# A four-image state-space and attention kernel: order of the first loads, four sets of output pieces, products on GpSimd

## The chip, the cores and the metric

The kernel is one launch on one core of a Trainium2 chip. The metric is device time in microseconds (us) of one execution. Engine names in the profile: PE is TensorE (PEld its weight loads), DVE is VectorE, ACT is ScalarE, POOL is GpSimd, SP is SyncE; a "q" behind the name (SPq, ACTq) marks what the engine's queue issues, its DMAs above all.

## The reference

Two layers act on four images `x` of 192 channels and 64 x 64 pixels (4096 positions), all in float32.

```
x = x + L0(_gn(x))      # group norm, in_proj, depthwise conv1d, SiLU, x_proj, dt_proj, softplus,
                        # a selective scan with 16 states, a 3x3 depthwise filter, out_proj, proj_out
x = x + L1(_gn(x))      # group norm, 1x1 and 3x3 depthwise convolution to q, k, v (192 channels each),
                        # l2-normalised attention in 4 heads over 4096 x 4096 positions, w_proj
h[t] = exp(delta[t] * A) * h[t-1] + delta[t] * u[t] * B[t];   y[t] = sum over n of h[t, n] * C[t, n]
out  = softmax(q_hat . k_hat * temperature) @ v ;   out = w_proj @ out + b_proj
```

## The kernel before, in words

Every image goes through four phases, each with its own barrier at the end: the layer-0 projections (`layer0_project`, names l0pre), the scan (`scan_and_attend`, names mix), the end of layer 0 (`layer0_finish`, names l0post) and the projections of layer 1 (`layer1_project`, names l1pre). Attention of an image is cut into 16 units (a head and 1024 queries), each of 32 steps, and is spread over the phases of the next image: 12 units in its scan, 2 in its l0post, 2 in its l1pre. So image 0 has a scan without attention, images 1 to 3 have all phases with attention (three passes of one loop), and image 3's attention runs by itself at the end (`scan=False`), followed by `layer1_finish`.

**The scan.** 192 steps `s`; a step is one of 4 groups `q` of states and one of two halves `e` of 64 channels, so steps 0 and 1 are (q 0, e 0) and (q 0, e 1), steps 2 and 3 have q 1. For each step ACT computes the decay `mix_da` (L925, `decay`), DVE the inflow `mix_ps_dbu` (L968, `inflow`) and the recurrence `mix_h` (L984, `recur`), POOL the product with C `mix_hc` (L952), and for each pair of steps PE sums over the states (L901, `add_states`). `load_rep(sp, i)` loads the repeated rows of delta and du of both halves, four DMAs of 512 KB; `load_bc(sp, j, q)` loads B and C of one q, two DMAs of 512 KB. The attention runs on PE and ACT in between: `scores` (L643) makes two 512-column halves of S, ACT takes the exponential into `mix_p` (L675), `weigh` (L656) multiplies with v. PE's list is one list: all of step g of the attention, and one `add_states` behind every fourth g. ACT's list begins with the loads of units 0 and 1 (`att.load(act, i)`: k, q and v of the head, seven DMAs, then four DMAs of q), three decays, and then for each g its share of the decays and one exponential. `decay(1)` waits for the half e 1 of `mix_rep`, `inflow(0)` for the half e 0 and for B and C of q 0. SP issues the scan's loads in a written order.

**The projections of layer 1.** Six blocks j of 96 channels: 0 and 1 are q, 2 and 3 are k, 4 and 5 are v. PE projects a block (L1352), ACT writes it padded (L1416), DVE filters it with nine taps in two halves (L1507 and L1510, `convolve`; blocks 1 to 4 take tap by tap both halves, block 5 one half after the other). For q and k, ACT and PE compute the lengths of the columns, which go to memory and come back turned (`length`, loaded by SP at L1296); DVE inverts them inside `convolve(j + 1)` (`invert`, L1534 and L1538, behind tap 3), SP stores the inverses and loads them broadcast (`inv_b`, L1304), and DVE normalises and splits the block (`normalize`, L1544, L1550, L1555), whose parts SP stores at L1309.

In the loop's three passes this phase also finishes the image before: `out = w_proj @ (o / den) + b_proj + x1`, in 8 pieces of 512 columns. SP, behind block 2's stores, waits for the attention's last results (`att.end`), loads the denominators (L1314), DVE inverts them behind tap 2 of block 4 (L1521), SP stores the inverses (L1317) and loads pieces 0 and 1 (`load_piece`: o, x1 and four broadcasts of the inverse denominators, L1277, L1279, L1284); ahead of piece 1 it waits for `tile_done` of the last projection. There are two sets of tiles for pieces. DVE multiplies a piece (L1529, `scale`) behind every second tap of block 5, PE multiplies with `w_proj` and adds x1 (L1388, L1390, `finish`), ACT adds the bias (L1477), SP stores the result (L1326) and then loads piece i + 2. PE's and ACT's list at the end is `tail`: eight transposes of v's first block, pieces 0 to 3, four transposes of the second, pieces 4 to 7, four transposes. ACT then stores v (L1469), and the phase ends when that store has landed.

## Time and profile before

| | |
|---|---|
| median of 3 runs | 7286.68 us (7281.19 to 7288.34) |
| profiled execution, its own time | 7284.87 us |
| its span, first to last instruction | 7283.0 us |
| PE busy | 5488.5 us, 75% |
| DVE busy | 5266.5 us, 72% |
| ACT busy | 4008.4 us, 55% |
| POOL busy | 1822.0 us, 25% |
| mean granted TensorE clock | 0.841 of full speed |

Busy shares are averages over phases with different limits. Around the span the execution has 1.87 us more (7284.87 less 7283.0). What ends a phase is read from the rows of that phase: a timeline row gives the start, the length, the engine, the line, the operation with its tiles, and in brackets how long the engine had been idle and what released it.

### The profile page before, as it was taken

The page shows a single profiled execution, that of the slowest core. Times are in us where ns is not written, and L with a number is a line of the kernel's source. Part 1 is how long each engine was busy: PE and PEld are TensorE (multiplying, and loading weights), DVE is VectorE, ACT ScalarE, POOL GpSimd, SP SyncE. Part 2 cuts the span into 40 slices and gives each one's busy share as a digit, 9 for nine tenths or more (in the row PEclk, how much of TensorE's full clock was granted, in tenths as well). Part 3 has the DMA queues.
Part 4 walks back from the last instruction along what each step waited for, and adds up shares of the span by engine and source line. Part 5 has one row for each costly group of instructions (what it writes and reads, how often), then busy time and mean ns, then how long its engine had stood idle before and what let it go on. Part 6 is the DMA issues. An engine that isn't in the chain of part 4 may idle for free. (4 is left out here: it accounts for less than half of the span.)

```text
span 7283.0 us, 89357 instructions
## 1 busy us (share of the span) xinstructions
PE 5488.5 (75%) x35084; PEld 2240.3 (31%) x35084; DVE 5266.5 (72%) x3726; ACT 4008.4 (55%) x3892; POOL 1822.0 (25%) x820
## 2 busy tenths in 40 slices
PE   6322215456999988667999898667999898679997
PEld 2000002122333333222333333222333233237764
DVE  6799988976999888767999878767999779600001
ACT  3322211226888745336888645236888645267774
POOL 0365630001555500002555400003555400000000
PEclk8555557667999998777999999777999899789998
DMA  3433330224333232434333222434333322422223
GB/s 103 156 107 110 101 116 20 64 100 176 125 116 119 81 104 51 105 121 168 127 109 126 89 89 54 113 116 165 121 120 121 121 65 45 119 39 38 35 37 76
DMA packets 220564, 722.55 MB, mean 99 GB/s; under 512 B 43660, under 2 KB 51288, under 8 KB 194872
## 3 DMA queue, kind: packets, MB, share of 16 engines
q1 hardware_dynamic: 207984, 656.88, 30.1%
q10 hardware_dynamic: 12136, 59.74, 2.6%
q8 instruction: 280, 4.59, 0.3%
q14 instruction: 164, 1.34, 0.1%
HBM read 507.29 MB, written 209.19 MB: 98 GB/s over the span
## 5 line engine op out<-in xcount | busy, mean ns | idle before, releaser
L952 POOL TENSOR_TENSOR mix_hc<-mix_h,mix_bc 128x1024 f32<-128x1024 f32 x768 | 1810.7, 2358 | 3348.8 <-DVE mix_ps_dbu L968 3330.1
L675 ACT ACTIVATE mix_p<-mix_ps_s,keep_temp 128x1024 f32<-128x1024 f32 x1664 | 1997.9, 1201 | 587.6 <-PE mix_ps_s L643 354.2
L984 DVE TENSOR_TENSOR_SCAN mix_h<-mix_da,mix_carry,mix_ps_dbu 128x1024 f32<-128x1024 f32 x768 | 1801.9, 2346 | 125.9 <-ACT mix_da L925 48.2
L643 PE MATMUL mix_ps_s<-mix_q,mix_k 96*64 96x512 f16 x9216 | 1199.9, 382 | 101.2 <-DMA mix_v<-scratch_v 101.2
L656 PE MATMUL mix_ps_o<-mix_p,mix_v 128*64 128x512 f32 x4608 | 1185.0, 593 | 12.4 <-ACT mix_o L699 12.4
L925 ACT ACTIVATE mix_da<-mix_rep,keep_a 128x1024 f32<-128x1024 f32 x768 | 875.3, 1140 | 542.8 <-DVE mix_h L984 513.2
L968 DVE TENSOR_TENSOR mix_ps_dbu<-mix_rep,mix_bc 128x1024 f32<-128x1024 f32 x768 | 947.5, 1234 | 163.4 <-DMA mix_bc<-scratch_bc 77.4
L901 PE MATMUL mix_ps_y<-mix_hc,keep_sel 128*32 128x512 f32 x3072 | 493.4, 720 | 599.7 <-POOL mix_hc L952 599.7
L1510 DVE SCALAR_TENSOR_TENSOR l1pre_qkv<-l1pre_pad,keep_dw,l1pre_qkv 96x2048 f32<-96x2048 f32 x384 | 880.6, 2339 | 3.7
L643 PEld LDWEIGHTS mix_ps_s<-mix_q,mix_k 96*64 96x64 f16 x9216 | 496.7, 109 | 1108.1 <-issue 517.9
L758 PE MATMUL mix_ps_o<-mix_p,mix_v 64*64 64x512 f32 x4096 | 646.8, 594 | 5.0 <-issue 5.0
L767 DVE COPY mix_o<-mix_ps_o 113x512 f32<-113x512 f32 x16 | 11.1, 691 | 832.5 <-PE mix_ps_o L758 832.5
L744 PE MATMUL mix_ps_s<-mix_q,mix_k 64*64 64x512 f16 x6144 | 565.6, 380 | 56.0 <-DMA mix_v<-scratch_v 46.2
L1171 DVE SCALAR_TENSOR_TENSOR l0post_acc<-l0post_pad,keep_le,l0post_acc 128x1024 f32<-128x1024 f32 (+1 forms) x448 | 476.8, 1123 | 2.3
L367 PE MATMUL l0pre_ps_ps<-l0pre_x,l0pre_in_proj 96*128 96x512 f32 x768 | 394.5, 678 | 101.5 <-ACT l0pre_z_silu L426 73.4
L1352 PE MATMUL l1pre_ps_ps<-between_x,l1pre_w_qkv 96*96 96x512 f32 x768 | 396.7, 671 | 25.1 <-DVE between_x L1489 25.1
L744 PEld LDWEIGHTS mix_ps_s<-mix_q,mix_k 64*64 64x64 f16 x6144 | 322.0, 108 | 268.9 <-issue 86.0
L656 PEld LDWEIGHTS mix_ps_o<-mix_p,mix_v 128*64 128x64 f32 x4608 | 322.6, 137 | 230.8 <-ACT mix_p L675 30.0
L901 PEld LDWEIGHTS mix_ps_y<-mix_hc,keep_sel 128*32 128x32 f32 x3072 | 64.7, 116 | 999.5 <-POOL mix_hc L952 864.7
L675 ACT ACTIVATE l0post_p<-l0post_ps_s,keep_temp 128x1024 f32<-128x1024 f32 x192 | 231.2, 1204 | 209.5 <-PE l0post_ps_s L643 209.3
L1416 ACT ACTIVATE l1pre_pad<-l1pre_ps_ps,keep_dw 96x512 f32<-96x512 f32 x192 | 131.5, 685 | 285.1 <-PE l1pre_ps_ps L1352 276.4
L1107 PE MATMUL l0post_ps_ps<-l0post_acc,keep_w_out 128*96 128x512 f32 x384 | 184.7, 618 | 123.5 <-DVE l0post_acc L1171 123.5
(163 smaller groups left out, 4589.9 us busy)
## 6 DMA issues: line engine op xcount, KB each, us to landing
mix_rep<-scratch_delta SPq DMA_DIRECT2D x192, 512.0 KB, 6.1
mix_rep<-scratch_du SPq DMA_DIRECT2D x192, 512.0 KB, 6.9
mix_bc<-scratch_bc SPq DMA_DIRECT2D x128, 512.0 KB, 5.5
scratch_u<-l0pre_u_conv SPq DMA_DIRECT2D x12, 2048.0 KB, 6.3
scratch_z<-l0pre_z_silu ACTq DMA_DIRECT2D x24, 1024.0 KB, 5.2
mix_u<-scratch_u SPq DMA_DIRECT2D x192, 128.0 KB, 3.0
scratch_y<-mix_y SPq DMA_DIRECT2D x192, 128.0 KB, 2.4
l0post_y_in<-scratch_y SPq DMA_DIRECT2D x24, 1024.0 KB, 6.5
```

Source lines behind the costliest of these rows:

```text
L643: mm = pe.matmul(self.s_ps[keys * 64:(keys + 1) * 64, g % self.s_bufs, cols], self.k[:, kv, t * 128 + keys * 64:t * 128 + (keys + 1) * 64] ...
L656: mm = pe.matmul(self.o_ps[half * VROW:(half + 1) * VROW, i % self.o_bufs, :], self.v[:, kv, t, :], self.p[:, g % 3, half * BANK:(half + 1 ...
L675: act.activation(self.p[:, g % 3, :], self.s_ps[:, g % self.s_bufs, :], ACT.Exp, bias=self.keep["temp"][:, 1, h:h + 1], scale=self.keep["t ...
L744: mm = pe.matmul(self.s_ps[keys * 64:(keys + 1) * 64, g % self.s_bufs, half * BANK:(half + 1) * BANK], self.k[half * 64:(half + 1) * 64, k ...
L758: mm = pe.matmul(self.o_ps[half * VROW:(half + 1) * VROW, i % self.o_bufs, keys, :], self.v[keys * 64:(keys + 1) * 64, kv, t, :], self.p[k ...
L901: mm = pe.matmul(y_ps[strip:strip + GC, :], keep["sel"][:, :], hc[:, (2 * k + e) % RC, half * BANK:(half + 1) * BANK], start=(q == 0), sto ...
L925: act.activation(da[:, s % RD, :], rep[:, i % 2, e, 0, :], ACT.Exp, scale=keep["a"][:, col:col + 1]).then_inc(da_ready, 1)
L952: pool.tensor_tensor(hc[:, s % RC, :], h[:, s % RH, :], bc[:, q, 1, :], ALU.mult).then_inc(hc_ready, 1)
L968: dve.tensor_tensor(dbu[:, :], rep[:, i % 2, e, 1, :], bc[:, q, 0, :], ALU.mult).then_inc(dbu_ready, 1)
L984: dve.tensor_tensor_scan(h[:, s % RH, :], da[:, s % RD, :], dbu[:, :], carry[:, col:col + 1], ALU.mult, ALU.add).then_inc(h_ready, 1)
L1171: ins = dve.scalar_tensor_tensor(dst, src, w, dst, ALU.mult, ALU.add)
L1510: ins = dve.scalar_tensor_tensor(dst, src, w, dst, ALU.mult, ALU.add)
```

## The change

In the scan: SP loads the half e 0 of `mix_rep` first, then B and C of q 0, then the half e 1, then B and C of q 1 to 3, u, and only then the second group's `mix_rep`. ACT loads only unit 0 ahead of its first decays; unit 1 (four DMAs) is loaded at attention step g = 4.

In the projections of layer 1: there are four sets of tiles for pieces in place of two (the third lies in `inv_b`, the fourth in `pad`), with waits ahead of the first load into each. The denominators go through `len_rows` and are loaded behind the length of block 3; DVE inverts them behind tap 7 of block 4; their inverses and piece 0 are handled between block 3's `inv_b` load and its stores, pieces 1 to 3 behind these stores, and piece i + 4 behind the store of piece i. POOL multiplies the pieces; DVE does not.

```diff
-                    load_rep(sp, 0)
+                    load_rep(sp, 0, range(0, 1))
                     load_bc(sp, 0, 0)
-                    load_bc(sp, 0, 1)
+                    load_rep(sp, 0, range(1, 2))
+                    for q in range(1, NQ4):
+                        load_bc(sp, 0, q)
+                    load_u(sp, 0)
                     load_rep(sp, 1)
-                    load_bc(sp, 0, 2)
-                    load_bc(sp, 0, 3)
-                    load_u(sp, 0)
...
-                for i in range(min(2, NU)):
+                for i in range(min(1 if scan else 2, NU)):
                     att.load(act, i)
...
                 for g in range(NG):
+                    if scan and g == KT // 8 and NU > 1:
+                        att.load(act, 1)
...
+        FIN = 4
-            den = inv_b[:, 0:HEADS * L // 128]
+            den = len_rows[:, 0:HEADS * L // 128]
...
-            cols, sem = slice(i * BANK, (i + 1) * BANK), fin_in[i % 2]
+            cols, sem, f = slice(i * BANK, (i + 1) * BANK), fin_in[i % FIN], i % FIN
+            if i == 1:
+                sp.wait_ge(tile_done, NQKV)
+            if i == 2:
+                sp.wait_ge(unit, 2 * NQK)
+            if i == 3:
+                sp.wait_ge(conv, NB - 1)
+            if i >= FIN:
+                sp.wait_ge(tile_done, tail_tile["finish", i - FIN, NCB - 1] + 1)
...
                     sp.wait_ge(len_stored, 64 * (j + 1))
                     sp.dma_start(length[:, :], flat(dram["len"])).then_inc(len_in, 16)
+                    if j == NQK - 1 and units:
+                        att.end(sp)
+                        sp.dma_start(den[:, :], dram["den"]...).then_inc(den_in, 16)
...
+                    if j == NQK - 1 and units:
+                        sp.wait_ge(den_inv, 1)
+                        sp.dma_start(dram["rden"]..., den[:, :]).then_inc(den_stored, 16)
+                        sp.wait_ge(den_stored, 16)
+                        load_piece(sp, 0)
                     dst = dram["q" if j < NCB else "k"]...
...
-                    if j == NQK - 2 and units:
-                        att.end(sp)
-                        (den load, wait, rden store, wait, pieces 0 and 1)
+                for i in range(1, FIN if units else 1):
+                    load_piece(sp, i)
...
-                    if i + 2 < PIECES:
-                        load_piece(sp, i + 2)
+                    if i + FIN < PIECES:
+                        load_piece(sp, i + FIN)
...
             def _(pool):
+                for i in range(PIECES):
+                    f = i % FIN
+                    pool.wait_ge(fin_in[f], 16 * (2 + HEADS) * (i // FIN + 1))
+                    pool.tensor_tensor(fin_o[f], fin_o[f], fin_r[f], ALU.mult).then_inc(scaled, 1)
...
-                        if half == 1 and k == 2 and j == NB - 2 and units:
+                        if half == 1 and k == 7 and j == NB - 2 and units:
                             dve.wait_ge(den_in, 16)
                             dve.reciprocal(den[:, :], den[:, :]).then_inc(den_inv, 1)
-                        if j == NB - 1 and k % 2 == 1:
-                            scale(half * 4 + k // 2)
```

## Rows read from the trace of the kernel before

**Rows 1.** One stretch of a scan: length, busy us by engine, granted clock 1.00, DMA.

```profile
3381.00:4145.00 764.00, 759.81 (x5284) 283.57 (x5282) 694.33 (x448) 638.86 (x577) 444.31 (x188) 1.00 0.35 114
```

**Rows 2.** Who waited for whom, 2960 to 3130 us (total, times, longest).

```profile
DVE l1pre_length L1534 <- DMA l1pre_length<-scratch_len: 24.6, 1, 24.6
DVE l1pre_p L1529 <- DMA l1pre_p<-scratch_rden: 19.4, 3, 7.7
```

**Rows 3.** Timeline around block 4's taps: SP, ACT, DVE; the last row two passes later.

```profile
2985.13 0.95 DVE L1521 RECIPROCAL l1pre_inv_b<-l1pre_inv_b 128x128 f32<-128x128 f32 x1 [1.53 <-DMA l1pre_inv_b<-scratch_den]
...
2987.81 0.35 SPq L1277 DMA_DIRECT2D l1pre_p<-scratch_o  x1
...
2992.32 1.00 ACTq L1445 DMA_DIRECT2D scratch_len<-l1pre_len_rows  x2
...
3008.59 1.83 SPq L1284 DMA_DIRECT2D l1pre_v<-scratch_rden  x4
3010.47 0.42 SPq L1296 DMA_DIRECT2D l1pre_length<-scratch_len  x1
3015.09 0.19 DVE L1534 TENSOR_SCALAR l1pre_length<-l1pre_length 128x64 f32<-128x64 f32 x1 [24.58 <-DMA l1pre_length<-scratch_len]
...
3015.79 22.61 DVE L1510 SCALAR_TENSOR_TENSOR l1pre_qkv<-l1pre_pad,keep_dw,l1pre_qkv 96x2048 f32<-96x2048 f32 x10
...
6257.54 0.20 DVE L1534 TENSOR_SCALAR l1pre_length<-l1pre_length 128x64 f32<-128x64 f32 x1 [24.34 <-DMA l1pre_length<-scratch_len]
```

**Rows 4.** Timeline, the same length load one block earlier, and its first user.

```profile
2932.83 1.32 ACTq L1445 DMA_DIRECT2D scratch_len<-l1pre_len_rows  x2
...
2935.83 0.35 SPq L1296 DMA_DIRECT2D l1pre_length<-scratch_len  x1
...
2937.52 0.19 DVE L1534 TENSOR_SCALAR l1pre_length<-l1pre_length 128x64 f32<-128x64 f32 x1 [5.07 <-DMA l1pre_length<-scratch_len]
```

**Rows 5.** Timeline, the tail of image 1's l1pre: DVE, PE, ACT, the next phase.

```profile
3049.52 1.34 DVE L1507 TENSOR_SCALAR l1pre_qkv<-l1pre_pad,keep_dw 96x2048 f32<-96x2048 f32 x1
...
3054.43 3.73 PE L1388 MATMUL l1pre_ps_ps<-l1pre_p,keep_w_proj 96*96 96x512 f32 x4 [9.79 <-DVE l1pre_p L1529]
...
3115.71 2.34 DVE L1510 SCALAR_TENSOR_TENSOR l1pre_qkv<-l1pre_pad,keep_dw,l1pre_qkv 96x2048 f32<-96x2048 f32 x1
...
3117.78 1.88 PE L1388 MATMUL l1pre_ps_ps<-l1pre_v,keep_w_proj 96*96 96x512 f32 x4
3122.93 0.49 PE L1378 MATMUL l1pre_ps_ps<-keep_ident,l1pre_qkv 96*128 96x96 f32 x4
...
3126.36 0.40 ACTq L1469 DMA_DIRECT2D scratch_v<-l1pre_vt  x1
```

**Rows 6.** Groups of instructions by line and form, whole execution (busy, mean ns, idle before).

```profile
L952 POOL TENSOR_TENSOR mix_hc<-mix_h,mix_bc 128x1024 f32<-128x1024 f32 x768 | 1810.7, 2358 | 3348.8 <-DVE mix_ps_dbu L968 3330.1 <-PE mix_ps_y L901 12.9 <-issue 5.7
L984 DVE TENSOR_TENSOR_SCAN mix_h<-mix_da,mix_carry,mix_ps_dbu 128x1024 f32<-128x1024 f32 x768 | 1801.9, 2346 | 125.9 <-ACT mix_da L925 48.2 <-DVE mix_carry L974 31.8 <-DVE mix_ps_dbu L968 7.1
L1529 DVE TENSOR_TENSOR l1pre_p<-l1pre_p 96x1024 f32<-96x1024 f32 x12 | 14.6, 1220 | 57.0 <-DMA l1pre_p<-scratch_rden 57.0
```

**Rows 7.** Timeline, the start of image 1's scan with attention.

```profile
1738.61 2.46 ACTq L613 DMA_DIRECT2D mix_q<-scratch_q  x4
...
1751.06 2.19 ACT L925 ACTIVATE mix_da<-mix_rep,keep_a 128x1024 f32<-128x1024 f32 x2 [5.28 <-DMA mix_rep<-scratch_du]
1752.85 4.61 PE L643 MATMUL mix_ps_s<-mix_q,mix_k 96*64 96x512 f16 x24 [33.64 <-DMA mix_v<-scratch_v]
1754.81 1.20 ACT L675 ACTIVATE mix_p<-mix_ps_s,keep_temp 128x1024 f32<-128x1024 f32 x1 [1.56 <-PE mix_ps_s L643]
...
1756.82 1.23 DVE L968 TENSOR_TENSOR mix_ps_dbu<-mix_rep,mix_bc 128x1024 f32<-128x1024 f32 x1 [22.34 <-DMA mix_bc<-scratch_bc]
1768.20 1.06 PE L901 MATMUL mix_ps_y<-mix_hc,keep_sel 128*32 128x512 f32 x8 [1.21 <-POOL mix_hc L952]
```

**Rows 8.** Timeline, the start of image 0's scan, which has no attention.

```profile
252.89 4.26 ACT L925 ACTIVATE mix_da<-mix_rep,keep_a 128x1024 f32<-128x1024 f32 x4 [1.71 <-DMA mix_rep<-scratch_du]
...
255.52 1.23 DVE L968 TENSOR_TENSOR mix_ps_dbu<-mix_rep,mix_bc 128x1024 f32<-128x1024 f32 x1 [11.21 <-DMA mix_bc<-scratch_bc]
```

42 lines of the change are left out of this document (18 added, 24 removed).

## The prediction

> **What bounds the kernel now.** I read the page's engine shares first: PE 75% and DVE 72% busy say that no engine bounds the whole, so each phase that the change touches is read by itself.
>
> In the scans with attention the busy time by stretch shows PE busy 759.8 of 764 us at full clock, DVE 694 and ACT 639 [rows 1]. PE bounds them. Whatever lets PE begin its attention later lengthens them one for one; an earlier DVE gains nothing. Image 0's scan has no attention; there DVE starts when B and C of q 0 have landed [rows 8].
>
> In the projections of layer 1 the list of waits shows two stalls of DVE, 24.6 us for block 3's lengths and 19.4 us for the pieces' inverse denominators [rows 2]. The timeline shows the first: the lengths are stored by 2993.3, but SP, which stands in front of piece 1 (it waits for the last projection), issues their load only at 3010.47, and DVE resumes at 3015.09 [rows 3]. Two passes later it is 24.34 us again [rows 3], and the products wait 57.0 us in all three passes [rows 6], so all passes are alike and I work in the times of the first. Its end is the store of v at 3126.36 [rows 5].
>
> **The change part by part.**
>
> *The length load.* It now stands ahead of everything that waits. One block earlier the load goes out 1.7 us after the stores are issued, and DVE starts 1.7 us after that [rows 4]. Here: 2993.3 + 1.7 + 1.7 = 2996.7 in place of 3015.09. DVE itself is ready at 3015.09 - 24.58 - 1.53 - 0.95 = 2988.0, as the old wait and inversion (0.95 us) of the denominators leave that place [rows 3]; so about 8.7 us of stall remain. From there 0.7 us of inversion, 22.6 us for ten taps and 0.95 us for the moved inversion give 3021.0 for block 4's end, against 3015.79 + 22.61 = 3038.4 [rows 3]: 17.4 us earlier. The normalising takes 3049.52 - 3038.4 = 11.1 us [rows 3, 5], so block 5 begins at 3032.1.
>
> *The products leave DVE.* Block 5 ran from 3049.52 to 3118.05, 68.5 us [rows 5]. Take away 19.4 us of waits [rows 2] and eight products of 1.22 us, 9.8 us [rows 6]: 39.3 us are left, and DVE would end at 3071.4.
>
> *The products on GpSimd.* POOL's product of 128x1024 takes 2.36 us [rows 6]; eight are 19 us, well below PE's 8 x 5.15. What they do to DVE no row shows: POOL's product runs beside the recurrence (2.35 us, one of its operands in PSUM), and its idle time ends by DVE's product L968, whose two operands lie in SBUF [rows 6]; the two never run at once. The taps are such instructions with two operands in SBUF. Bounds: 0 us, and a full 2.36 us of DVE per product. The second is nearer to what L952's wait shows, a product kept apart from DVE's, and I take it: 8 x 2.36 = 18.9 us, DVE's end 3090.3. The Trainium skill speaks against this edit: its page "SBUF — State Buffer", section "Who interferes with whom", says that a VectorE instruction with two SBUF inputs and a GpSimd instruction that reads SBUF share one read interface, and that one blocks fully for the whole of the other. By that rule DVE pays the full price, by an unshared path nothing; no row here has shown either.
>
> *The pieces.* The denominators' inversion ends two taps before block 4's end, 3016.5; the first piece's load followed 1.7 us behind it [rows 3] and does so again, 3018.2. A piece's six DMAs take 2.8 us to issue (0.46 each, from four in 1.83), and the queue behind them was empty 4.6 us later (3010.47 to 3015.09) [rows 3]. Piece 0 is there at 3025.6 and scaled by 3028. Pieces 1 to 3 are queued on SP behind block 3's last store, which waits for the end of the normalising, now 3032.1 + 2.4 = 3034.5. Piece 1 then lands at 3042, waits for a tap in progress, and is scaled at about 3046. PE needs 3122.93 - 3117.78 = 5.15 us a piece at the upper clock level; a first piece behind a pause costs 3 us more (four matmuls 3.73 us in place of 1.88) [rows 5]. Seven pieces: 3046 + 36 + 3 + 3.1 (four transposes between) = 3088.2. Pieces 4 to 7 are loaded three pieces ahead, 15 us against 8 to load and scale, so they hide. The last transposes wait for DVE's 3090.3, and v is stored 3.4 us behind their start [rows 5]: 3093.7. The gain is 32.7 us a pass, 98.1 in three. v's store itself lands behind it as before.
>
> *The scan's loads, image 0.* The loads land one by one in their order; B and C of q 0 take the place of half e 1, which landed at 252.9, and DVE, released at 255.5, starts then [rows 8]. Half e 1 lands at 255.5, before DVE's second step needs it. Gain 2.7 us on DVE's chain, which bounds this scan.
>
> *The scan's loads, images 1 to 3.* Half e 1 takes the old place of B and C, 1756.8, where it landed at 1751.06 [rows 7]. DVE would start 5.8 us earlier, which is worth nothing. But ACT's list has `decay(1)` and `decay(2)` ahead of the first exponential. v lands as before (1752.85: the same bytes stand before it), and PE's first scores are ready, but the exponential waits. As ACT's four q loads are gone, SP's loads after v may have the pace of rows 8 (2.7 us a pair): e 1 between 1755 and 1756.8, I take 1755.8. The decays (2.19) end at 1758.0, the first exponential is 3.2 us late (1754.81) [rows 7]. The first two exponentials then follow each other at once, so PE loses about 2.5. At g = 4 ACT issues the four loads of unit 1, 2.46 us [rows 7], in the middle of exponentials that PE waits for: about 2.0 of it reaches PE. PE's 1.21 us wait for POOL at its first sum over states [rows 7] is gone, in part in the other passes: -1.0. Sum +3.5 us a scan, 10.5 in three. Bounds: -1.2 (all hidden), and 3.2 + 2.5 + 1.5 for one more climb of the clock (24 matmuls took 4.61 us at the start) = 7.2.
>
> *Sum.* -98.1 - 2.7 + 10.5 = -90.3. The profiled execution's own time is 7284.87 (span 7283.0 and 1.87 around it), 1.8 below the median of 7286.68. 7284.87 - 90.3 = 7194.6, on the median's scale 7196.
>
> **The rivals.**
>
> *R1, no contention.* GpSimd's products cost DVE nothing. Piece 1 lands at 3040, PE ends its pieces at 3084.7, DVE is done at 3071.4, v is stored at 3088.1: 38.3 us a pass, total 7286.7 - 114.9 + 7.8 = 7180. For it: POOL's product beside the recurrence is not lengthened [rows 6]. Against: that instruction's operands are other ones.
>
> *R2, GpSimd starved (the other side).* DVE's taps follow each other with hardly a gap, and if they win each time, no product runs until the last tap, 3071.4. Then PE has all eight pieces ahead of it: 3073.8 + 41.2 + 3 + 3.1 + 3.4 = 3124.5, a gain of 1.9 us a pass, 5.6 in all, below the 7.8 that the scans lose: 7289, and 7303 if these lose 7.2 each. It decides from the point at which the first product starts after 3070.7. Against: a release by semaphore stands between dependent taps of block 5, in which POOL can step in.
>
> *R3, the clock.* PE stays at 1.2 GHz through the pieces. Twelve matmuls of 0.88 us are 10.6 us a piece, v is stored at 3126.6, nothing is gained: 7295. Against: at 3117.78 the engine is at its upper level 8 us after a pause [rows 5].
>
> *R4, the edit doesn't do what it says.* The length load lands late for another reason, such as `att.end` or the queue, and block 4 ends where it did. Then only 14 us a pass come from block 5: 7251. Against: the attention's results are stored before the lengths are.
>
> *R5, the scans' start is dear.* Upper bound in each of three scans, else as forecast: 7207; with a worse landing of the reordered loads up to 7230.
>
> **How the numbers follow.** Forecast 50%, R1 25%, R2 7%, R3 3%, R4 5%, R5 10%. The range takes in R1 with its scans' lower bound (7180 - 12) and R5: 7168 to 7230; R2, R3 and R4, 15%, stay out. Faster by over 0.2% (what a measurement of this kernel can tell, 14.6 us, so below 7272) is forecast, R1, R4 and R5: 0.90. Within 0.2%: most of R2 and R3, 0.08. Slower: 0.02.
>
> **What would show it.** In the profile after: L1534's wait in block 4 about 9 us in place of 24.6; the POOL product's mean near 2.4 us; taps of block 5 with 2.4 us gaps or twice their length in eight places (R1: none; R2: all products behind the last tap); PE without pauses from piece 1 on; the first exponential of images 1 to 3's scans about 3 us later against the phase's start and a hole of 2.5 us on ACT at g = 4; DVE's first inflow 5 us earlier there without a shorter scan. Wrong is the prediction if v's store is less than 25 us earlier a pass, or if the scans with attention get shorter.

## The result and the profile after

The changed kernel takes 7187.41 us, the median of 4 runs (7184.34 to 7195.35), against 7286.40 us for the kernel before beside it: a ratio of 0.9867, 95% interval 0.985 to 0.9884. The prediction was 7196 (7168 to 7230). The profiled execution of the changed kernel is the slowest of its four, 7195.35 us (span 7193.2, mean granted clock 0.846), 89.5 below the profiled one of before; the forecast's sum was -90.3.

| phase, lengths in us from the first DMA of one phase to that of the next | before | after | difference | forecast |
|---|---|---|---|---|
| l1pre with attention, image 1 | 394.2 | 361.7 | -32.6 | -32.7 |
| image 2 | 392.0 | 359.0 | -33.0 | -32.7 |
| image 3, with the start of the phase behind it | 477.2 | 446.4 | -30.8 | -32.7 |
| scan of image 0 | 768.9 | 767.3 | -1.6 | -2.7 |
| scans of images 1 to 3 | 807.3, 807.8, 807.3 | 809.5, 809.1, 809.0 | +5.2 | +10.5 |

The rest, phases that the change doesn't touch, differs by +3.3 us in all. So all of the gain is in the projections of layer 1, and the three scans with attention give a little of it back.

The length of a whole pass also holds some 2 us of scatter that has nothing to do with the change: block 4 of a pass with attention starts 223.9 to 226.5 us behind the pass's first DMA, in either kernel. Counted from block 4's start to the store of v, the three passes take 154.4, 154.1 and 153.4 us before and 124.0, 121.3 and 121.4 after: 30.5, 32.8 and 31.9 us less, where 32.7 were forecast. Of image 1's -32.6 in the table 30.5 lie in this stretch and the rest outside it.

The timeline of the changed kernel, where image 1's l1pre now runs (its block 4 starts 4.84 us earlier in absolute time than in the rows of before). Columns as in [rows 3]:

```profile
2991.14 0.20 DVE L1544 TENSOR_SCALAR l1pre_length<-l1pre_length 128x64 f32<-128x64 f32 x1 [7.87 <-DMA l1pre_length<-scratch_len]
3009.85 0.94 DVE L1540 RECIPROCAL l1pre_len_rows<-l1pre_len_rows 128x128 f32<-128x128 f32 x1
...
3013.40 1.83 SPq L1299 DMA_DIRECT2D l1pre_p<-scratch_rden  x4
3015.15 4.48 DVE L1554 TENSOR_TENSOR l1pre_qkv<-l1pre_qkv,l1pre_inv_b 96x2048 f32<-96x2048 f32 x2
3019.14 9.37 POOL L1358 TENSOR_TENSOR l1pre_p<-l1pre_p 96x1024 f32<-96x1024 f32 x1 [274.43 <-DMA l1pre_p<-scratch_rden]
...
3026.34 3.25 DVE L1526 TENSOR_SCALAR l1pre_qkv<-l1pre_pad,keep_dw 96x2048 f32<-96x2048 f32 x1
...
3029.44 5.34 SPq L1299 DMA_DIRECT2D l1pre_v<-scratch_rden  x4
...
3041.94 4.14 POOL L1358 TENSOR_TENSOR l1pre_v<-l1pre_v 96x1024 f32<-96x1024 f32 x1 [13.44 <-DMA l1pre_v<-scratch_rden]
...
3055.89 26.92 DVE L1529 SCALAR_TENSOR_TENSOR l1pre_qkv<-l1pre_pad,keep_dw,l1pre_qkv 96x2048 f32<-96x2048 f32 x8
...
3087.63 0.49 PE L1397 MATMUL l1pre_ps_ps<-keep_ident,l1pre_qkv 96*128 96x96 f32 x4
...
3091.07 0.40 ACTq L1488 DMA_DIRECT2D scratch_v<-l1pre_vt  x1
```

The first row answers to L1534 of [rows 3]: the wait for block 3's lengths is 7.87 us in place of 24.58. The last three answer to [rows 5]: VectorE is done with block 5 at 3082.8, TensorE starts the last transposes at 3087.63, v is stored at 3091.07, against 3126.36 before. With the 4.84 us taken off, that is 30.5 us from block 4's start on.

The groups of the changed kernel by line and form (busy us, mean ns | idle before), which answer to [rows 6]:

```profile
L954 POOL TENSOR_TENSOR mix_hc<-mix_h,mix_bc 128x1024 f32<-128x1024 f32 x768 | 1811.2, 2358 | 2619.5 <-DVE mix_ps_dbu L970 2567.5 <-PE mix_ps_y L901 46.2 <-issue 5.7
L1529 DVE SCALAR_TENSOR_TENSOR l1pre_qkv<-l1pre_pad,keep_dw,l1pre_qkv 96x2048 f32<-96x2048 f32 x384 | 916.4, 2432 | 4.5
L1526 DVE TENSOR_SCALAR l1pre_qkv<-l1pre_pad,keep_dw 96x2048 f32<-96x2048 f32 x48 | 74.7, 1584 | 49.6 <-ACT l1pre_pad L1435 49.0
L1358 POOL TENSOR_TENSOR l1pre_p<-l1pre_p 96x1024 f32<-96x1024 f32 x6 | 36.1, 6014 | 831.0 <-DMA l1pre_p<-scratch_rden 831.0
L1358 POOL TENSOR_TENSOR l1pre_pad<-l1pre_pad 96x1024 f32<-96x1024 f32 x6 | 22.8, 3799 | 10.5 <-DMA l1pre_pad<-scratch_rden 10.5
```

VectorE's dependent taps (L1529) have grown from 880.6 us of busy time before to 916.4, and the first taps (L1526) from 63.0 to 74.7, though their number and size are the same: 47.5 us for 24 products, 2.0 us each. GpSimd's product in the scan (L954) still takes 2358 ns; the same engine's product of a piece, 96x1024, takes 3799 ns in these six cases. Over all 24 products it is 4.1 us in the mean, and 3.4 us without the first product of each pass.

The start of image 1's scan in the changed kernel, which begins at 1730.42 (SP's first DMA), answers to [rows 7]:

```profile
1745.99 1.23 DVE L970 TENSOR_TENSOR mix_ps_dbu<-mix_rep,mix_bc 128x1024 f32<-128x1024 f32 x1 [15.39 <-DMA mix_bc<-scratch_bc]
...
1750.05 2.19 ACT L925 ACTIVATE mix_da<-mix_rep,keep_a 128x1024 f32<-128x1024 f32 x2 [9.52 <-DMA mix_rep<-scratch_du]
...
1752.14 2.28 ACT L675 ACTIVATE mix_p<-mix_ps_s,keep_temp 128x1024 f32<-128x1024 f32 x2
1753.38 1.92 PE L643 MATMUL mix_ps_s<-mix_q,mix_k 96*64 96x512 f16 x8 [1.13 <-ACT mix_p L675]
...
1758.60 1.75 ACTq L613 DMA_DIRECT2D mix_q<-scratch_q  x4
...
1767.26 1.05 PE L643 MATMUL mix_ps_s<-mix_q,mix_k 96*64 96x512 f16 x8
```

VectorE's inflow waits 15.39 us in place of 22.34. ScalarE's second and third decays wait 9.52 us for half e 1, and the first exponential comes behind them, 21.7 us into the phase; before it was 20.3. TensorE loses 1.13 us and then computes scores at the lower clock level (eight matmuls 1.92 us; 1.03 us from 1759 on). The last row is the scores of attention step g = 8, 36.7 us behind ScalarE's first load of the phase; in the kernel before they start at 34.7. From there to the last scores of the scan it takes 757.1 to 757.2 us, before and after and in each scan with attention of every kernel below but late_decays. So what the front of such a scan costs or gives is read at step 8, and reaches the last scores one for one; behind these a scan takes another 14.8 to 15.7 us.

### The profile page after: what moved, and what is told of

Same layout as the page of the kernel before. It is cut to its first block and busy times, and to the rows that moved or that the text cites. A ratio compares the mean times of both kernels' runs of the same rounds, so it can differ in the third digit from the quotient of the medians.

```text
span 7193.2 us, 89365 instructions
## 1 busy us (share of the span) xinstructions
PE 5475.3 (76%) x35084; PEld 2230.8 (31%) x35084; DVE 5290.3 (74%) x3702; ACT 4015.2 (56%) x3892; POOL 1921.6 (27%) x844
## 3 DMA queue, kind: packets, MB, share of 16 engines
q1 hardware_dynamic: 207984, 656.88, 30.5%
## 5 line engine op out<-in xcount | busy, mean ns | idle before, releaser
L954 POOL TENSOR_TENSOR mix_hc<-mix_h,mix_bc 128x1024 f32<-128x1024 f32 x768 | 1811.2, 2358 | 2619.5 <-DVE mix_ps_dbu L970 2567.5
L1529 DVE SCALAR_TENSOR_TENSOR l1pre_qkv<-l1pre_pad,keep_dw,l1pre_qkv 96x2048 f32<-96x2048 f32 x384 | 916.4, 2432 | 4.5
L656 PEld LDWEIGHTS mix_ps_o<-mix_p,mix_v 128*64 128x64 f32 x4608 | 323.4, 137 | 231.5 <-ACT mix_p L675 30.8
```

The lines of the kernel that those rows point to most:

```text
L656: mm = pe.matmul(self.o_ps[half * VROW:(half + 1) * VROW, i % self.o_bufs, :], self.v[:, kv, t, :], self.p[:, g % 3, half * BANK:(half + 1 ...
L954: pool.tensor_tensor(hc[:, s % RC, :], h[:, s % RH, :], bc[:, q, 1, :], ALU.mult).then_inc(hc_ready, 1)
L1529: ins = dve.scalar_tensor_tensor(dst, src, w, dst, ALU.mult, ALU.add)
```

## Experiments: the two halves of the change

**a_only.** The kernel before with the change's order of the scan's first loads, and nothing else.

```diff
-                    load_rep(sp, 0)
+                    load_rep(sp, 0, range(0, 1))
                     load_bc(sp, 0, 0)
-                    load_bc(sp, 0, 1)
+                    load_rep(sp, 0, range(1, 2))
...
-                for i in range(min(2, NU)):
+                for i in range(min(1 if scan else 2, NU)):
```

> Only the scan's loads are changed, the projections of layer 1 stand as before. Theory: 7286.4 + 3.6 = 7290; in the profile image 0's scan 1.6 us shorter (B and C of q 0 land first), the others 1.3 to 2.2 us longer, because decay(1) waits for half e 1 some 3 us longer and ACT issues four loads at g = 4. My forecast's sizes (-2.7 and +3.5 a scan) would give 7294. Rival (the order of need pays): 7278 or below, with the scans with attention shorter.

Measured: 7283.06 us (11 runs), ratio 1.0003 (0.9994 to 1.0012). The half is worth nothing that the total can show; in its profile the scans with attention took 809.2, 812.5 and 809.2 us against 807.3 to 807.8 before, image 0's scan 767.3 against 768.9.

The traces of the other kernels help here. Six traces have the change's order of loads in the scans with attention (after, a_only, dve_products, two_sets, pieces_early, pieces_early_pool); these 18 scans take 808.9 to 812.5 us; the six scans with the old order (before, b_only) take 806.1 to 808.1. So the loss is there, some 2 us a scan. Image 0's scan has the changed order in nine traces and takes 766.5 to 769.1 us, with its first inflow 8.9 to 11.6 us into the phase; the two traces of the old order have 768.9 and 769.1, with 11.4 and 11.6. In all eleven the scan ends 757.5 to 757.6 us behind its first inflow. So that scan is bound from its first inflow on, as forecast, but its 1.6 us are one draw out of a scatter of 2.6 us, and a gain is not shown.

**b_only.** The changed kernel with those loads put back.

```diff
-                    load_rep(sp, 0, range(0, 1))
+                    load_rep(sp, 0)
...
-                for i in range(min(1 if scan else 2, NU)):
+                for i in range(min(2, NU)):
```

> Only the projections of layer 1 are changed (length load first, four sets, products on GpSimd); the scan's loads stand as in the kernel before. Theory (the scans' start costs in three scans what it gives in one, or more): the three scans with attention return to about 807.5 us from 809.2, image 0's to 768.9 from 767.3, so the total is 3.6 us below the changed kernel, 7184. Rival 1 (the reordered loads were worth something): the total is above the changed kernel's 7187.4, by up to 8 us. Rival 2: the phases' differences of 1 to 2 us are noise and the two are equal.

Measured: 7185.22 us (7183.96 to 7190.23), ratio 0.9867 (0.9852 to 0.9882): the whole gain, 2 us better than the changed kernel, which no interval tells from it. Its scans with attention are back at 808.1, 808.1 and 806.1 us. So the layer-1 part does it alone.

**dve_products.** The changed kernel, with its four sets and its early loads, but VectorE multiplies again, behind every second tap of block 5.

```diff
             def _(pool):
-                for i in range(PIECES):
-                    pool.wait_ge(fin_in[f], ...)
-                    pool.tensor_tensor(fin_o[f], fin_o[f], fin_r[f], ALU.mult).then_inc(scaled, 1)
...
+                        if j == NB - 1 and k % 2 == 1:
+                            scale(half * 4 + k // 2)
```

> The changed kernel with the eight products back on VectorE, behind every second tap of block 5; four sets and all loads as changed. Theory 1 (a GpSimd product stops the taps for about its own 2.36 us): block 5's taps are 2.35 us again, products cost 1.2 us each, DVE's block 5 is some 7 us shorter less its waits for pieces 1 and 2 (about 7 us), v's store 0 to 3 us earlier a pass, total 7178 to 7188. Theory 2 (GpSimd takes the work away at little cost, that is where the gain came from): total 7187.4 + 3 x 9.8 = 7217 or more.

Measured: 7178.30 us (7172.32 to 7188.2), ratio 0.9862 (0.9847 to 0.9878). The groups of this kernel:

```profile
L1525 DVE SCALAR_TENSOR_TENSOR l1pre_qkv<-l1pre_pad,keep_dw,l1pre_qkv 96x2048 f32<-96x2048 f32 x384 | 880.6, 2339 | 3.7
L1543 DVE TENSOR_TENSOR l1pre_v<-l1pre_v 96x1024 f32<-96x1024 f32 x6 | 7.3, 1217 | 16.3 <-DMA l1pre_v<-scratch_rden 16.3
```

The taps are back at 2339 ns, and only the second set's products wait (16.3 us in three passes; 57.0 us before, [rows 6]). The move to GpSimd brings nothing: the products cost VectorE 1.22 us each by itself and 2.0 us each beside GpSimd. In the changed kernel that price is hardly felt, since TensorE and not VectorE ends the phase there: from block 4's start to the store of v a pass takes 120.1 to 120.5 us here and 124.0, 121.3 and 121.4 in the changed kernel. That is 6 of the 9 us between the two medians; the rest lies outside these stretches.

**two_sets.** dve_products with `FIN = 2`.

```diff
-        FIN = 4
+        FIN = 2
```

> The changed kernel with products on VectorE and two sets of pieces in place of four: what is left in layer 1's projections is the order of the length load and of the denominators. Theory: the 24.4 us stall falls to 8, 17.4 us a pass; the waits for the pieces' inverse denominators stay, 19 us a pass or a little more since piece 1 now stands behind block 3's stores; 7286.4 + 3.6 - 3 x 17.4 = 7238, up to 7250. Rival (the sets are what counts): above 7265.

Measured: 7237.73 us (7224.91 to 7239.56), ratio 0.9938 (0.9924 to 0.9951). Its products wait again:

```profile
L1543 DVE TENSOR_TENSOR l1pre_p<-l1pre_p 96x1024 f32<-96x1024 f32 x12 | 14.6, 1220 | 39.4 <-DMA l1pre_p<-scratch_rden 39.4
L1543 DVE TENSOR_TENSOR l1pre_v<-l1pre_v 96x1024 f32<-96x1024 f32 x12 | 14.6, 1218 | 15.6 <-DMA l1pre_v<-scratch_rden 15.3
```

So of the 103 us from before (7281.08) to dve_products nearly all have two causes of about the same size. By the medians 43 us come from the denominators and the length load standing earlier in SP's list, 59 from the two further sets of tiles. By the lengths of the three l1pre phases (394.2, 392.0 and 477.2 before; 373.9, 373.5 and 460.4 here; 358.6, 359.8 and 444.4 in dve_products) it is 56 and 45, and from block 4's start to the store of v 54 and 47 (135.8 to 136.1 us a pass here). This kernel's profiled run is the fastest of its five, 12.8 below their median, so the two ways of counting don't meet more closely.

## Experiments: VectorE beside GpSimd

**contend.** Stages of 12 instructions of 96x2048 on VectorE and six products of 96x1024 on GpSimd, alone or beside each other.

```diff
+    dve.scalar_tensor_tensor(b[:, :], a[:, :], w[:, 0:1], b[:, :], ALU.mult, ALU.add)    # chain: each waits for the one before
+    dve.scalar_tensor_tensor(b[:, :], a[:, :], w[:, 0:1], pm[:, :], ALU.mult, ALU.add)   # psum: pm in PSUM
+    pool.tensor_tensor(po[:, :], po[:, :], pr[:, :], ALU.mult)
```

> Does no part of the reference's computation; it copies x to out and measures, in stages of their own, 12 VectorE instructions on 96x2048 and 6 GpSimd products on 96x1024: a chain of taps alone, products alone, chain and products, free taps and products, taps whose second operand lies in PSUM and products, tensor_scalar alone, tensor_scalar and products, free taps alone. Theory (the two engines exclude each other when both read two SBUF operands): chain alone 12 x 2.35 us, with products longer by about 6 x 2.36 = 14 us; the free taps leave GpSimd starved and are not lengthened until they end; with PSUM no change on either side; tensor_scalar (1.34 us) is lengthened too. Rival (bandwidth is split): both are slower by a like share in every pairing, PSUM too.

Its groups by line and form; n in a tile's name is a stage without GpSimd's products, p one with them:

```profile
L120 DVE SCALAR_TENSOR_TENSOR chain_p_b<-chain_p_a,chain_p_w,chain_p_b 96x2048 f32<-96x2048 f32 x12 | 40.2, 3347 | 0.4
L120 DVE SCALAR_TENSOR_TENSOR chain_n_b<-chain_n_a,chain_n_w,chain_n_b 96x2048 f32<-96x2048 f32 x12 | 28.2, 2348 | 0.4
L129 DVE SCALAR_TENSOR_TENSOR psum_p_b<-psum_p_a,psum_p_w,psum_p_ps_pm 96x2048 f32<-96x2048 f32 x12 | 28.1, 2344 | 0.4
L133 DVE TENSOR_SCALAR tensor_scalar_p_b<-tensor_scalar_p_a,tensor_scalar_p_w 96x2048 f32<-96x2048 f32 x12 | 27.7, 2310 | 0.4
L142 POOL TENSOR_TENSOR chain_p_po<-chain_p_po,chain_p_pr 96x1024 f32<-96x1024 f32 x6 | 23.7, 3946 | 14.5 <-DVE chain_p_ps_pm L113 14.1
L125 DVE SCALAR_TENSOR_TENSOR free_p_b<-free_p_a,free_p_w,free_p_b 96x2048 f32<-96x2048 f32 x6 | 20.4, 3396 | 0.0
L133 DVE TENSOR_SCALAR tensor_scalar_n_b<-tensor_scalar_n_a,tensor_scalar_n_w 96x2048 f32<-96x2048 f32 x12 | 16.1, 1342 | 0.4
L142 POOL TENSOR_TENSOR psum_p_po<-psum_p_po,psum_p_pr 96x1024 f32<-96x1024 f32 x6 | 14.1, 2352 | 30.4 <-DVE psum_p_ps_pm L113 30.0
L142 POOL TENSOR_TENSOR none_p_po<-none_p_po,none_p_pr 96x1024 f32<-96x1024 f32 x6 | 14.0, 2337 | 56.8 <-DVE none_p_ps_pm L113 56.4
```

Six products lengthen twelve taps by 12.0 us, 2.0 us a product, and are themselves lengthened from 2337 to 3946 ns. The free taps, which don't wait for the one before, are lengthened just so (3396 ns in place of 2342 in this half of them): they don't starve GpSimd, as had been expected. With one operand of the tap in PSUM both run at full speed, 2344 and 2352 ns, so a split of bandwidth, the rival, falls; the recurrence of [rows 6], which has one operand in PSUM too, fits this, but was not tried itself. The first taps' form, `tensor_scalar`, with one operand in SBUF, pays as well: 11.6 us for six products. The Trainium skill's page "SBUF — State Buffer", section "Who interferes with whom", says both: two SBUF inputs on VectorE contend with a GpSimd instruction that reads SBUF, and `tensor_scalar` can in its two-port modes. These rows agree with both, though no row tells in which mode `tensor_scalar` ran.

**contend_normalize.** The same for the forms of the normalising, not waiting for the one before.

```diff
+    form = ("multiply", "cast", "subtract")[i // 2 % 3]
+    dve.tensor_tensor(t, t, c, ALU.mult); dve.tensor_copy(u, t); dve.tensor_tensor(u, t, u, ALU.subtract)
```

> Not the kernel: a measurement of two engines beside each other, which does none of the computation and copies the input to the output. Seven stages of 12 VectorE instructions of 96x2048 that follow each other without waiting for the one before, alone or beside six GpSimd products of 96x1024: the mix of block 3's normalising (two products, two conversions to float16, two subtractions) alone and beside GpSimd, products alone and beside, conversions alone and beside, subtractions beside. Open: in the changed kernel the first GpSimd product took 9.37 us beside the normalising, and the normalising was not longer. Theory 1, a VectorE instruction that is already queued keeps the shared path, whatever its form: GpSimd's first product lasts as long as VectorE's run of them, and VectorE's are not lengthened. Theory 2, it is the form (conversions or float16 results): GpSimd's products are 3.9 us beside plain products, as beside the taps, and much longer only beside the conversions or subtractions.

The timeline of its second stage, GpSimd's products there, and two groups of the stages without GpSimd:

```profile
59.00 2.29 DVE L125 TENSOR_TENSOR normalize_p_b<-normalize_p_b,normalize_p_c 96x2048 f32<-96x2048 f32 x1
61.21 4.42 DVE L125 TENSOR_TENSOR normalize_p_d<-normalize_p_d,normalize_p_c 96x2048 f32<-96x2048 f32 x1
65.56 3.35 DVE L127 CAST normalize_p_hf<-normalize_p_b 96x2048 f16<-96x2048 f32 x1
...
59.05 24.03 POOL L138 TENSOR_TENSOR normalize_p_po<-normalize_p_po,normalize_p_pr 96x1024 f32<-96x1024 f32 x6 [58.61 <-DVE normalize_p_ps_pm L117]
...
L125 DVE TENSOR_TENSOR multiply_n_b<-multiply_n_b,multiply_n_c 96x2048 f32<-96x2048 f32 x6 | 13.7, 2280 | 0.0
L127 DVE CAST cast_n_hf<-cast_n_b 96x2048 f16<-96x2048 f32 x6 | 7.3, 1216 | 0.0
```

Both theories fall. The instruction that is running keeps the path to its end, then the other engine has one, whatever the form: 4.42 us for a product of VectorE that takes 2.28 alone, 3.35 for a conversion that takes 1.22.

**first_product.** One product released in the middle of the normalising or of taps, as in the kernel.

```diff
+    pool.wait_ge(landed, 16)        # or the fourth or sixth tap, or the normalising's first product
+    pool.tensor_tensor(p[:, :], p[:, :], r[:, :], ALU.mult)
```

> Not the kernel: a measurement of two engines beside each other, which does none of the computation and copies the input to the output. Open: in the changed kernel the first GpSimd product, released in the middle of block 3's normalising, took 9.1 to 9.4 us in all passes and ended 2.2 us after the start of the tap that follows, and the normalising was not longer; in contend_normalize the same forms alternated with products one to one from the second instruction on. Six stages, each with four taps on VectorE, then the normalising as the kernel has it (or six taps that don't wait for the one before), then a tensor_scalar and three dependent taps. One product is released by a DMA in the middle of the normalising; the same in the middle of taps; one by the normalising's first product; one by the sixth tap; one at the start of the normalising, and three from there. Theory 1, it is the normalising as the kernel has it: a product released inside it ends 2.2 us after its end (7 to 9 us long) wherever the release comes from, and one in the middle of taps is at most 4.5 us. Theory 2, it is a product that comes while VectorE's instructions are running one behind the other: all of the products released in the middle are held to the end, taps or normalising, and only those that are there before the first instruction alternate. Theory 3, neither: all are 4.5 us or less, and the cause lies elsewhere in the kernel (its memory places, its DMA traffic).

GpSimd's timeline, first and fourth stage:

```profile
36.48 3.80 POOL L168 TENSOR_TENSOR normalize_dma_p<-normalize_dma_p,normalize_dma_r 96x1024 f32<-96x1024 f32 x1 [36.04 <-DMA normalize_dma_r<-in_x]
...
208.57 4.38 POOL L168 TENSOR_TENSOR taps_sixth_p<-taps_sixth_p,taps_sixth_r 96x1024 f32<-96x1024 f32 x1 [53.95 <-DVE taps_sixth_qkv L128]
```

No product took more than 4.44 us. Theory 3: the 9.1 to 9.4 us of the kernel's first product (8.7 to 9.4 in the nine passes of the three kernels in which GpSimd multiplies), beside a normalising that isn't lengthened, have a cause that stays open. It costs nothing there, because piece 1 isn't loaded before 3041.94 anyway.

## Experiments: earlier pieces, earlier attention

**pieces_early.** dve_products with piece 1 loaded right behind piece 0, and pieces 2 and 3 between the two stores of block 3.

```diff
                         load_piece(sp, 0)
+                        load_piece(sp, 1)
...
+                        if j == NQK - 1 and part == 1 and units:
+                            load_piece(sp, 2)
+                            load_piece(sp, 3)
...
-                for i in range(1, FIN if units else 1):
-                    load_piece(sp, i)
```

> Products on VectorE, four sets, and pieces 1 to 3 loaded ahead of or between block 3's stores. Theory (piece 1 stood behind SP's wait for the normalising, and behind the store of v in the DMA queues): DVE's 5.7 us wait for piece 1 goes, DVE's block 5 takes 49 us and bounds the tail, v's store 5 to 6 us earlier a pass, total 7178.3 - 16 = 7162. Rival (the piece still lands late, since the queues and not SP's order set it): within 3 us of 7178.

Measured: 7165.93 us (7159.15 to 7170.21), ratio 0.9841 (0.9827 to 0.9854), 12 us better than dve_products. Its timeline:

```profile
3038.74 1.21 DVE L1545 TENSOR_TENSOR l1pre_v<-l1pre_v 96x1024 f32<-96x1024 f32 x1
...
3081.59 0.49 PE L1395 MATMUL l1pre_ps_ps<-keep_ident,l1pre_qkv 96*128 96x96 f32 x4
```

Piece 1's product has no wait, and VectorE's 48.8 us of block 5 (3029.31 to 3078.15) are all work. The phases are 353.3, 352.3 and 439.1 us, 5.2, 7.4 and 5.3 shorter than in dve_products. The gain is near the 16 us expected, but VectorE doesn't bound the tail: it ends 3.4 us ahead of the last transposes, and TensorE has no pause above 0.6 us from piece 0's first matmul, at 3034.23, to them.

**pieces_early_pool.** The same loads, with GpSimd multiplying: against pieces_early it differs by the engine of the products alone.

```diff
+                    pool.tensor_tensor(fin_o[f], fin_o[f], fin_r[f], ALU.mult).then_inc(scaled, 1)
-                            scale(half * 4 + k // 2)
```

> The changed kernel (products on GpSimd) with piece 1 loaded behind piece 0 and pieces 2 and 3 between block 3's two stores: against pieces_early only the engine of the products differs. Theory 1, GpSimd's product takes its own length from VectorE's taps: block 5 then takes 39.3 us and 8 x 2.36, against 39.3 and 8 x 1.22 on VectorE, so VectorE ends 9 us later, at 3087 in place of 3078 in the first pass, and with the pieces there in time that is the end: some 6 us a pass later than pieces_early, 7166 + 18 = 7184 (7178 to 7188). So early pieces would be worth next to nothing while GpSimd multiplies. Theory 2, the two engines overlap here or TensorE stays the end: 7166 to 7172.

Measured: 7188.79 us (7184.18 to 7196.31), ratio 0.9876 (0.9861 to 0.9891): 23 us behind pieces_early, no better than the changed kernel. Its timeline:

```profile
3035.91 3.25 DVE L1528 TENSOR_SCALAR l1pre_qkv<-l1pre_pad,keep_dw 96x2048 f32<-96x2048 f32 x1
...
3066.15 3.15 PE L1399 MATMUL l1pre_ps_ps<-keep_ident,l1pre_qkv 96*128 96x96 f32 x16 [4.01 <-DVE l1pre_qkv L1531]
3069.43 22.96 DVE L1531 SCALAR_TENSOR_TENSOR l1pre_qkv<-l1pre_pad,keep_dw,l1pre_qkv 96x2048 f32<-96x2048 f32 x8
3092.92 0.49 PE L1399 MATMUL l1pre_ps_ps<-keep_ident,l1pre_qkv 96*128 96x96 f32 x4
```

Block 5 takes 56.5 us on VectorE in place of 48.8; TensorE stands 4.01 us for its first half, ahead of the transposes in the middle, comes back at the lower clock level (the four matmuls behind them take 3.70 us) and has no pause above 0.6 us from there to the last ones. VectorE's end, 3092.4, is 0.5 us ahead of these. Here the price of the shared path is on the path that sets the end, by way of the first half. The three phases are 15 us longer than in pieces_early, near the 18 expected; the other 8 us of the difference between the medians no row of these phases explains.

**attention_first.** dve_products; in the scans with attention SP waits for unit 0's loads before its own and loads unit 1 itself, ScalarE's first decay stands behind attention step g = 2 and not ahead of all exponentials.

```diff
+                    if NU:
+                        sp.wait_ge(att.loaded[0], att.need(0))
                     load_rep(sp, 0, range(0, 1))
...
-                    for s in range(ahead):
-                        decay(s)
...
+                        while done < min(ahead + (ALL - ahead) * (g + 1) // NG, max(0, g - 2)):
+                            decay(done)
+                            done += 1
```

> Products on VectorE; in the scans with attention SP waits until unit 0 of the attention has landed before it loads anything, loads unit 1 itself behind its first loads, and ACT does no decay ahead of the first three exponentials. Theory (PE bounds these scans from its first scores, and VectorE has 70 us to spare): unit 0 lands at 9 to 11 us into the phase in place of 18, the first exponential is 9 to 11 us earlier, less some 2 us of PE's wait for the first sum over states: 7 to 9 us a scan, 7178.3 - 24 = 7154. Rival (the scan's chain is the bound after all, at the start or the end): no gain, or slower by the 8 us that its first inflow comes later.

**both.** pieces_early and attention_first together.

> The last two together. Their places are apart, so the gains add: 7138 if both theories hold.

Measured: attention_first 7174.33 us (7170.01 to 7178.11), ratio 0.9855 (0.984 to 0.987), 4 us better than dve_products, inside the two intervals; both 7159.20 us (7156.16 to 7168.8), ratio 0.9835 (0.9821 to 0.9848), 7 us better than pieces_early. It is the fastest kernel of the study, 28 us below the changed one. Some 24 us were expected of the attention. The timeline of both:

```profile
1745.12 1.20 ACT L675 ACTIVATE mix_p<-mix_ps_s,keep_temp 128x1024 f32<-128x1024 f32 x1 [7.83 <-PE mix_ps_s L643]
...
1759.10 1.15 ACT L929 ACTIVATE mix_da<-mix_rep,keep_a 128x1024 f32<-128x1024 f32 x1 [7.04 <-DMA mix_rep<-scratch_du]
...
1761.39 1.92 PE L643 MATMUL mix_ps_s<-mix_q,mix_k 96*64 96x512 f16 x8 [6.27 <-ACT mix_p L675]
1763.10 1.92 PE L656 MATMUL mix_ps_o<-mix_p,mix_v 128*64 128x512 f32 x4
...
1768.52 1.05 PE L643 MATMUL mix_ps_s<-mix_q,mix_k 96*64 96x512 f16 x8
```

The first exponential is there 12.4 us behind ScalarE's first load, against 21.6 in the changed kernel (1730.59 to 1752.14): 9.1 us gained. Behind the fourth exponential ScalarE's second decay waits 7.04 us for half e 1, which SP's later loads bring later; the exponentials stand behind it, TensorE idles 6.27 us and comes back at the lower clock level. In image 1 the scan from that first load (1732.71 here) to its end is 808.5 us against 809.4. The last row is step 8 again: it starts 35.8 us behind the first load and not 36.7, so of the 9.1 us of the front 0.9 are left there, and these are the 0.9 us of the scan. The three scans of attention_first reach step 8 3.8, 3.2 and 3.2 us earlier than those of dve_products and are 3.9, 3.2 and 2.9 us shorter: 10 us of the 24. So the theory was right in that the scan follows TensorE's start, and wrong in that the second decay takes back most of what the first exponential had gained.

**late_decays.** both, with the first decay behind g = 8 and every sum over states later. The edit adds four (`+ 4` becomes `+ 8`), but in steps of the scan, each of which is two attention steps: sum k stood ahead of step g = 4k + 8 and now stands ahead of g = 4k + 16, eight attention steps later and not four, as the expectation has it.

```diff
-                        while done < min(ahead + (ALL - ahead) * (g + 1) // NG, max(0, g - 2)):
+                        while done < min(ahead + (ALL - ahead) * (g + 1) // NG, max(0, g - 8)):
...
-                    while scan and 2 * done < ALL and (2 * done + 4) * NG <= g * ALL:
+                    while scan and 2 * done < ALL and (2 * done + (8 if NU else 4)) * NG <= g * ALL:
```

> The kernel 'both' with ScalarE's first decay behind attention step g = 8 in place of g = 2, and every sum over states four attention steps later, in the three scans with attention; nothing else. Open: why attention first gave some 5 us a pass where 8 were forecast. Theory 1, ScalarE's order: its second decay waits for half e 1 and holds the exponentials behind it, TensorE has nothing for 5.1 us and runs at the lower clock level for three rounds of scores after that, and later waits 1.3 us for GpSimd. With all of it gone a pass is 7 to 9 us shorter: 7159 less 24 is 7135 (7130 to 7142). Theory 2, the front of the scan is not what sets its length (a later wait takes what the front gives, VectorE's chain or the end of the scan): 7153 or more. The later start of VectorE's chain, some 9 us, costs nothing by theory 1, since it has about 70 us of slack.

Measured: 7524.22 us (7512.93 to 7529.47), ratio 1.0336 (1.0321 to 1.035), 365 us above both: far from theory 1's figure, and above theory 2's bound for a reason that neither named. The front does what theory 1 said: nine exponentials come without a wait for half e 1, TensorE is at the upper level from 1747.3 on, 6.8 us behind its first scores, and step 8 is reached 25.6, 26.0 and 24.9 us behind ScalarE's first load, against 35.8, 35.7 and 32.3 in both. But each scan with attention takes 914 to 917 us in place of 795 to 798. The waits of the scan of image 1 in late_decays, and the same two in both:

```profile
DVE mix_y L1000 <- PE mix_ps_y L905: 119.1, 24, 12.5
POOL mix_hc L958 <- PE mix_ps_y L905: 117.7, 31, 11.4
...
DVE mix_y L1000 <- PE mix_ps_y L905: 17.1, 13, 3.6
POOL mix_hc L958 <- PE mix_ps_y L905: 8.4, 6, 1.4
```

and that scan by busy time (columns as in [rows 1]):

```profile
1740.00:2654.00 914.00, 811.80 (x5376) 296.46 (x5376) 726.82 (x455) 653.11 (x588) 461.52 (x192) 0.94 0.30 100
```

GpSimd and VectorE each wait over 100 us longer for the sums on TensorE than in both, and the scan has grown by 116 (914.2 less 798.0). Two places of the program hold them. The products with C have four buffers, so a late sum stops GpSimd. And `mix_y`, VectorE's reading of the sums of a finished group, stands in VectorE's list ahead of the third recurrence of the next group: it waits in each of the 24 groups. By the written order ScalarE's decays and the exponentials behind them follow; this kernel's TensorE is busy for 811.8 of 914 us. Which of the two places weighs more was not tried. Two things were changed at once. That the waits come back in every group, and that TensorE is ahead of both until the first sum (step 16 at 41.4 us against 51.8), speaks for the sums and against the later decays as the cause, but no run has the one without the other; whether the front's 9 us can be kept stays open.

## Why the prediction was right, point by point

*The length load.* Right in place and size. Block 4's start to block 5's start takes 59.2 to 59.4 us in place of 77.0 to 77.6, 17.4 us less by the forecast and 17.7 to 18.3 by the traces. The stall was forecast at 8.7 us and is 7.87; SP had stood in front of piece 1's wait for the last projection, as [rows 3] were read.

*The price of the products on VectorE.* Right in kind, and a sixth too high: 2.36 us each were taken, the upper bound; the traces have 2.0 (47.5 us for 24) and contend 2.0 (12.0 for six). R1, no contention, falls with them. The choice had rested on the row of L952, whose idle time ends by a VectorE product of two SBUF operands [rows 6]. That row was no evidence of a price: the program itself makes GpSimd wait for that product (`pool.wait_ge(dbu_ready, ...)`). So no row of before bore on the price, and that the choice came out nearly right is partly luck; contend shows the price.

*What ends the phase.* Here the mechanism was wrong, and two terms nearly cancelled. VectorE was to end last, 2.1 us behind TensorE's pieces, so that its price for the products set the end; in the traces it ends 4.8, 2.0 and 1.9 us ahead of the last transposes, and TensorE's pieces set the end. The price that was taken stood in for pieces that came late. In the first pass product 0 falls into the normalising, most of whose time it doesn't lengthen, so block 5 takes 56.5 us and not 58.2, and it begins 0.9 us earlier than forecast. Piece 1 was to be scaled at 3046 in the times of before, 3041 in those of after; it was scaled at 3046.1. SP needed 5.34 us for its four broadcasts where 1.83 were taken from [rows 3]; they are issued behind the store of block 3's second half. Scaling piece 1 took GpSimd 4.14 us. So v was stored 2.2 us later than the forecast (3088.9 in these times). The other two passes had 5.57 and 5.42 us for the broadcasts, but their piece 1 was scaled 2.3 and 2.4 us earlier against block 5's start, and from block 4's start v is stored at 121.3 and 121.4 us, where the forecast has 121.8 and R1 116.2.

*The clock and starvation.* R3 was wrong: in the first pass TensorE began pieces 0 and 1, each behind a wait (7.10 and 9.22 us), at the lower level (four matmuls 3.73 us, as in [rows 5]), and ran the later ones in 1.88 to 1.93. R2's mechanism did not decide: it shows in product 0 alone, and beside the taps the two engines alternate (contend). R4 is excluded by the 7.87 us.

*The scans.* Image 0: 1.6 us of 2.7 in this pair of traces, and no gain that the other traces confirm (a_only). Images 1 to 3: the sign was right, the size too large, 1.7 us each of 3.5. The first exponential came 1.5, 0.5 and 0.7 us late against the phase's start and not 3.2, and step 8 of the attention 1.9, 1.7 and 1.7 us late against ScalarE's first load; in image 1 TensorE lost 1.13 us and some matmuls at the lower level. The four loads at g = 4 take ScalarE's queue 1.75 us and leave the engine idle for 0.72 us, not 2.5, and TensorE has no pause there. a_only gives the sum of all scans as 2 us (-4 to +9).

*The sum.* -90.3 forecast, -89.5 in the profiled runs, -99 in the medians; the profiled run of after lies 7.9 above its median, so the agreement of the first two to 1 us is partly chance. The median, 7187.41, lies as near to R1's 7180 as to the 7196; what decides between them is not the total but the taps (2432 ns in the mean in place of 2339) and contend. A sign named in advance did not come: GpSimd's products were to take near 2.4 us, and took 4.1 in the mean. And three side sums of the prediction are off by 1.5 to 3 us by its own terms: R2's upper time is 7300 and not 7303 (image 0's 2.7 us are left out), R4's 7252.5 and not 7251, and the scans' lower bound takes 14 us off R1 and not 12.

*What it missed in the change.* The gain doesn't need GpSimd. The prediction compared the edit with VectorE's waits and products together, 19.4 and 9.8 us; dve_products shows that the four sets take the waits away alone, and that the 9.8 us of products are cheaper on VectorE than 16 to 17 us of blocked taps. In the changed kernel that difference falls off the path that sets the end; with the pieces there in time (pieces_early against pieces_early_pool) it costs 23 us.

## What to carry to other kernels

Before moving an elementwise operation to GpSimd, look at what VectorE runs beside it: if those instructions read two operands from SBUF, the move costs VectorE most of the product's length there (2.0 of 2.34 us here), which can be more than doing it itself (1.22 us). When an engine's in-order queue has one wait that is not yet due, read what is queued behind it; here 17 us a pass stood behind a load that nobody needed yet. Where a phase's front was changed, look for the first point behind which all traces run alike (here step 8 of the attention) and read the gain there: in both a first exponential 8 to 9 us earlier was worth 0.6 to 3.8 us at that point. Test one delay at a time, and count it in the program's own steps: sums that came eight attention steps later, tried together with later decays, went with a loss of 365 us.

## What the runs showed of the hardware

- VectorE and GpSimd hand the shared path over from instruction to instruction, whatever VectorE's form: beside a 96x1024 product a multiplication takes 4.42 us in place of 2.28, a subtraction 4.42, a conversion 3.35 in place of 1.22 (contend_normalize). With one operand of the taps in PSUM there is no price: 2344 ns beside the products, where the taps with both operands in SBUF take 2348 alone (the PSUM form alone was not run).
- A `tensor_scalar` with a single SBUF operand pays too: 1342 ns alone, 2310 ns in the mean beside six products.
- SP took 5.34 us to issue four broadcast loads behind a store (5.57 and 5.42 in the other passes, 6.22 in pieces_early), and 1.83 us for piece 0's four with no store just ahead of them. That the queue was full with the store's packets is an inference from this order, not tried.
- One product of GpSimd took 9.1 to 9.4 us beside a normalising that it didn't lengthen, in all three passes of the changed kernel; two measurements built to show it gave at most 4.44 us. The cause is open.
- From attention step 8 to the last scores a scan with attention takes 757.1 to 757.2 us in all 30 scans of the ten kernels other than late_decays: once TensorE has its attention running, nothing up to the last scores varies.
